# Row maximum as the bias of ScalarE's exponential, instead of a VectorE subtraction, in the last narrow attention

## What was changed

`BIASED` names the attentions in which the maximum goes to ScalarE as a bias. Before, it was empty; now it holds L3. There, VectorE's two 128x512 subtractions in each round give way to one 128x8 multiplication by -0.25, in place in `tiny`, and ScalarE reads the scores from PSUM in four instructions of 128x128 per half, one for each head with its own bias column. The semaphore of both halves is now the same one, `shift0` or `shift1`. L0, L2 and the self-attention stay as they are, and the lists of turns and their number do not change.

```diff
-BIASED = ()
+BIASED = ("L3",)
```

## The computation

```python
x = x + tanh(g_xattn[3]) * L3_xattn(layernorm(x), ctx, ctx, Wq, bq, Wk, bk, Wv, bv, Wo, bo)
...
# L3_xattn, for each head h, with head size 16
scores = q_h @ k_h.T                        # [128, 128]
p = softmax(scores * 16 ** -0.5, axis=-1)   # exp(0.25 * (s - max s)) / sum
out_h = p @ v_h
```

## Where the time went without the edit

| what | value |
|---|---|
| time, median of 3 runs | 2757.68 us (2757.0 to 2760.97) |
| the profiled execution, own time | 2766.47 us |
| the profiled execution, span | 2765.2 us |
| mean granted TensorE clock | 0.985 |
| TensorE matmul busy | 2572.4 us (93%) |
| VectorE busy | 2178.5 us (79%) |
| ScalarE busy | 1667.6 us (60%) |
| GpSimd busy | 1138.0 us (41%) |

### Profiler output for the unedited kernel

The page is one execution under the profiler, slowest core; times in us unless marked ns, Lnnn a source line. Parts: engine busy times, 40 slices in busy tenths (PEclk is TensorE's granted clock), DMA queues, the critical chain, the costliest instruction groups (busy, mean ns, idle before and its releaser), DMA issues.

```text
span 2765.2 us, 60903 instructions
## 1 busy us (share of the span) xinstructions
PE 2572.4 (93%) x23748; PEld 2107.8 (76%) x23748; DVE 2178.5 (79%) x4794; ACT 1667.6 (60%) x4537; POOL 1138.0 (41%) x1981
## 2 busy tenths in 40 slices
PE   6798989898899999898999999999999999999999
PEld 4686878677677877777788777788887778788777
DVE  6779697878688686977777677778878787878998
ACT  3575766666566666766566556556656565655544
POOL 2142323323433544334554454434333343435776
PEclk9899999999999999999999999999999999999999
DMA  5000000000011221100011221100000000000110
GB/s 190 5 19 14 19 11 18 17 13 21 13 44 43 72 71 47 32 15 22 15 55 49 70 79 40 38 25 20 9 27 22 13 22 17 24 3 24 35 33 26
DMA packets 84168, 92.15 MB, mean 33 GB/s; under 512 B 15332, under 2 KB 77288, under 8 KB 83880
## 3 DMA queue, kind: packets, MB, share of 16 engines
q1 hardware_dynamic: 75432, 59.91, 7.0%
q0 software_dynamic: 8448, 28.34, 3.5%
HBM read 65.36 MB, written 22.85 MB: 32 GB/s over the span
## 4 chain that ended last, share of the span: by engine, by line
PE 46%; DVE 34%; POOL 8%; ACT 6%; issue 4%; DMA 1%; SPq 0%; DVEq 0%; POOLq 0%; ACTq 0%
PE psum L377 10%; PE psum L353 9%; PE psum L346 8%; DVE tiny L730 5%; PE psum L403 5%; DVE big L738 4%; PE psum L415 2%; PE psum L370 2%; PE psum L532 2%; DVE big L817 2%; PE psum L360 2%; DVE big L821 2%; ACT big L1263 2%; DVE xn L711 2%; PE psum L367 2%
## 5 line engine op out<-in xcount | busy, mean ns | idle before, releaser
L377 PE MATMUL psum<-ident,big 128*128 128x128 f32 x2784 | 423.6, 283 | 38.8 <-ACT big L1219 16.2
L1219 ACT ACTIVATE big<-big 128x512 f32<-128x512 f32 x512 | 313.3, 630 | 206.7 <-DVE big L738 205.3
L377 PEld LDWEIGHTS psum<-ident,big 128*128 128x128 f32 x2784 | 316.5, 143 | 118.4 <-ACT big L1219 43.5
L1382 POOL TENSOR_SCALAR tiny<-mv 128x1 f32<-128x1 f32 x224 | 55.8, 249 | 735.4 <-DVE mv L701 733.3
L730 DVE TENSOR_REDUCE tiny<-psum 128x8 f32<-128x1024 f32 x256 | 312.4, 1220 | 46.9 <-PE psum L403 42.0
L738 DVE TENSOR_TENSOR big<-psum,tiny 128x512 f32<-128x512 f32 x512 | 329.9, 686 | 8.8
L403 PE MATMUL psum<-head_keys,small 64*128 64x256 f32 x2048 | 289.9, 403 | 29.8 <-ACT small L1174 11.2
L1399 POOL TENSOR_TENSOR head_keys<-big,head_rows 128x512 f32<-128x512 f32 x256 | 267.0, 1055 | 0.2
L403 PEld LDWEIGHTS psum<-head_keys,small 64*128 64x128 f32 x2048 | 186.0, 189 | 83.2 <-issue 57.8
L1424 POOL TENSOR_TENSOR big<-big,tiny 128x512 f32<-128x512 f32 x128 | 135.5, 1062 | 238.8 <-DVE tiny L773 238.2
L1263 ACT ACTIVATE big<-psum,tiny 128x128 f32<-128x128 f32 x512 | 181.8, 384 | 41.5 <-DVE tiny L768 41.2
(11 more groups left out here) (334 smaller groups left out, 6598.7 us busy)
## 6 DMA issues: line engine op xcount, KB each, us to landing
ctxT<-in_ctxT SPq DMA_DIRECT2D x64, 128.0 KB, 2.2
after_L_xattn<-x SPq DMA_DIRECT2D x64, 128.0 KB, 1.7
mixture_out<-spare SPq DMA_DIRECT2D x46, 128.0 KB, 1.8
x_in<-in_x SPq DMA_DIRECT2D x32, 128.0 KB, 2.2
mixture_in<-xn SPq DMA_DIRECT2D x32, 128.0 KB, 1.7
x_in<-after_L_xattn SPq DMA_DIRECT2D x32, 128.0 KB, 2.1
w_bits<-after_L_xattn SPq DMA_DIRECT2D x32, 128.0 KB, 2.1
spare<-in_L_w SPq DMA_DIRECT2D x2, 1024.0 KB, 6.5
```

Source lines behind the costliest of these rows:

```text
L377: last = pe.transpose(bank[:, k * P:(k + 1) * P], src[:, k * P:(k + 1) * P], identity)
L1219: last = act.activation(flat, flat, ACT.Exp, scale=DH ** -0.5)
```

## Forecast, written ahead of the run

TensorE was taken as the limit in the second half. It was to regain 11 us of idle time and lose some 3 us to late halves and queued evictions: minus 8 us, so 2750 us, range 2733 to 2773.

## On the chip

The kernel now needs 0.59% more time.

The changed kernel takes 2773.3 us (median; 2772.85 to 2775.9), the kernel before 2757.34 us beside it: ratio 1.0059, 95% interval 1.0044 to 1.0074. It is slower by 0.59%, some 16 us. The prediction was 2750 us, faster, with a range of 2733 to 2773 us: the change went the other way, and the measured time lies just above the range.

What follows compares the result with a forecast made beforehand.

Steps and rivals of the forecast that it cites:

- TensorE as the limit: Second half, where L3 runs: TensorE busy 95.68% is the limit, so only its idle 4.3%, about 55 us, can be won.
- The wait that was to be won: TensorE's idle time is partly a wait for the exponential, itself waiting for VectorE's subtraction: 105.2 us of ScalarE idle time.
- The work moved: L3: VectorE net minus 75 to 80 us; ScalarE plus 83 us, as 128 exponentials become 512 of 128x128.
- The price of a piece: A 128x128 exponential with bias on ScalarE takes 0.32 us back to back, so a half costs 1.28 us instead of 0.63.
- The tiny multiplication: 64 tiny multiplications added on VectorE, put at 0.1 to 0.2 us each with their wait.
- The gain from VectorE: VectorE's shorter turn starts other lanes' work up to 1.3 us earlier; TensorE regains a fifth of its idle time, 11 us.
- the price of ScalarE's time: TensorE loses some 3 us to late second halves and evictions queued behind the longer exponentials.
- The latency: After the maximum, first half ready at about 1.4 us (was 1.3), second at 2.7 (was 2.0); latency hardly gains.
- The way to the other side: Other lanes' PSUM copies queue behind L3's exponentials; TensorE waits 0.2 us more on 128 halves, VectorE wins nothing: 2780 us.

## Review

### Why the prediction was wrong

**The main cause.** The change moved work from VectorE to ScalarE, and ScalarE's added time cost more than VectorE's saved time brought. Since each head has its own bias column, ScalarE must run one 128x128 exponential for each head: four pieces at 0.278 us each, 1.11 us for half a round (four heads), where one 128x512 exponential without a bias took 0.63 us. With VectorE's savings kept and one biased 128x512 exponential per half put back, the kernel took 2751.21 us, 0.9968 of before; the changed kernel stands at 1.0059. The four pieces therefore cost 0.91%, 25 us, for 53 us more on ScalarE, and the rest of the change gained some 9 us. With VectorE's subtractions kept and the exponential split into four pieces without a bias, the kernel lost 9 us for 26 us more on ScalarE. So about half of ScalarE's added time comes from the split itself, and the other half goes with the bias column that each piece reads.

**TensorE as the limit: right.** It was busy 95.68% of the second half before and 95.36% after. The loss appears on TensorE: its transposes stood still 12.7 us for the exponentials of this attention in the changed kernel, 0.6 us with one exponential per half. Between the traces of these two kernels TensorE's idle time in all grew by 14.9 us and its busy time by 6.2 us.

**The wait that was to be won: small.** The forecast pointed to 105.2 us in which ScalarE idled until a subtraction was done. That was idle time of ScalarE, not of TensorE, and of all three narrow attentions of that stretch. Over the whole kernel, TensorE's transposes waited 16.2 us for the exponentials of the four narrow attentions before, and 14.4 us for those of the other three in the changed kernel, so an estimated 2 us belonged to the attention that was changed.

**The work moved: direction right, sizes too large.** Forecast were 75 to 80 us less on VectorE and 83 us more on ScalarE; the busy times changed by -62.6 and +55.7 us. The price of a piece, 0.32 us, came from bias instructions that ran in pairs. The first of a run overlaps with nothing ahead of it, so in runs of four or eight a piece costs less, 0.278 us. For VectorE, two subtractions in a row took 1.29 us and not twice 0.686 us. The tiny multiplication had been put at 0.1 to 0.2 us without a row; it took 0.171 us (median). An error that overstated ScalarE's work cannot be why its cost came out too small.

The Trainium skill, page "ScalarE: Activation LUTs", section "What ACT_TABLE_LOAD costs", puts an ACTIVATE with a bias column at about 280 ns + 0.833 ns per column, one with immediates at 186 ns + 0.833 ns, and the overlap of neighbours at about 93 ns. For 128 columns that makes an estimated 387 and 293 ns; the traces have medians of 391 ns with a bias column and 295 ns without. For 512 columns the estimates are 706 and 612 ns; the traces have 688 ns (with a bias, read from PSUM) and 630 ns (in place). So the fixed part, which a split pays four times, and the extra of a bias column are both visible here. The overlap came out larger for the biased pieces: they followed each other by 256 ns, which is 391 - 256 = 135 ns.

**The gain from VectorE: near in size, with luck.** Some 11 us were forecast, as a fifth of TensorE's idle time, a share that no row gave; with one exponential per half the kernel gained 9 us. VectorE did come free earlier: over the 64 rounds it started its next work for another lane or stage 0.33 us after the end of the maximum (median) instead of 1.24 us. When its turn was filled up again with 96 us of idle operations, and the exponentials came as early as without them, the time rose by 34 us over that kernel, so a longer turn of VectorE costs time at this place. These operations took longer than the subtractions had, so they do not give the exact worth of the shorter turn: 60 us saved brought 9 us, 0.15 us for each, and 96 us added cost 34 us, 0.35 us for each.

**The step that failed: the price of ScalarE's time.** The prediction allowed 3 us for late second halves and for copies queued behind longer exponentials, while ScalarE held only 6% of the chain that ended last and was busy 58% of the second half. The term measured 25 us. The share of the chain described the old kernel; with the longer exponentials ScalarE rose to 11% of it. Two things are behind the cost:
- *Occupancy.* With one exponential per half, and two idle copies of 0.53 us each put behind the second half, where they delay neither half, the kernel lost 13 us for 46 us of ScalarE time. ScalarE works through one fixed order, and copies out of PSUM that TensorE needs, of the same and of other lanes, stand behind. The copy of the first transposed half ended 1.28 us after its transpose instead of 0.79 us, and TensorE's waits for such copies, ahead of the products with the values, rose from 5.3 to 8.2 us. In the changed kernel the copy ended 1.30 us after the transpose, against 0.82 us before.
- *Lateness.* With one such idle copy ahead of each half instead, the loss was 19 us: some 6 us more for halves that were ready at 1.68 and 2.90 us after the maximum instead of 1.26 and 2.08. The intervals of these two kernels touch, so the 6 us are not secured. In the changed kernel the medians were 1.72 and 2.99 us, against 1.39 and 1.99 before.

Some 6 us of the 25 are left over between the kernel with an idle copy ahead of each half (1.0037) and the changed kernel (1.0059). ScalarE was 5 us busier there and the second half 0.09 us later, and the two intervals overlap, so whether the small instructions have a further cost stays open.

**The latency: right for a free ScalarE only, and not read to its end.** The forecast had the halves ready at 1.4 and 2.7 us and called that nearly no change. Where ScalarE was free when the maximum was ready, the first half did come after 1.4 us; the medians were 1.72 and 2.99 us. And the delay was not harmless: TensorE's transposes of the two halves ended 0.57 us apart before and 1.03 us apart now, since it stopped between them.

**The way to the other side** named in the prediction was: copies queued behind the exponentials, TensorE waiting 0.2 us more on each of 128 halves, and nothing won from VectorE. That adds up to 25.6 us and so to 2783 us, not the 2780 us given. 25 us is also what the four pieces cost, but the agreement is partly luck: the 0.2 us came from no row, and queued copies by themselves made an estimated 13 us of it. That nothing would be won from VectorE was wrong by 9 us, hence 2773 us.

### What to carry to other kernels

An engine that is busy 60% of the time and holds 6% of the chain is not free: here each microsecond added to ScalarE cost 0.3 to 0.5 us (13 us for 46 with idle copies, 25 us for 53 in the change itself). Nor is a microsecond saved worth as much as one added costs: the 60 us taken from VectorE brought 0.15 us each. When work moves between engines that both feed the limiting one through a fixed order, price what is added at least as high as what is saved until a trace says otherwise. Count also what the form of the work costs on its new engine: an operand for each head turned one instruction into four. And look whether results that used to arrive back to back now arrive apart, since the limiting engine then stops twice.

### What the runs showed of the hardware

Neighbouring 128x128 instructions of ScalarE follow each other at the same distance in a pair and in a long run. Eight biased exponentials from PSUM took 2.18 us at 391 ns each, that is (2.18 - 0.39) / 7 = 0.256 us from one to the next; a pair of bias instructions from PSUM in the kernel before took 0.64 us at 0.38 us each, 0.26 us from one to the next:

```profile
1940.19 0.64 ACT L1174 ACTIVATE small<-psum,w_L2bq 128x128 f32<-128x128 f32 x2
```

Operations of VectorE that only touched SBUF, two inputs of 128x384 each, had a median of 551 ns, but single ones took up to 2097 ns, while the subtractions that read PSUM stayed between 678 and 693 ns. Each of the 19 operations that took over 700 ns, of 192, overlapped in time with a two-input operation of GpSimd, as here, where three in a row took 3.03 us:

```profile
2206.75 1.04 POOL L1407 TENSOR_TENSOR head_keys<-big,head_rows 128x512 f32<-128x512 f32 x1
...
2207.73 3.03 DVE L741 TENSOR_TENSOR extra<-ident 128x384 f32<-128x384 f32 x3
...
2209.29 1.05 POOL L1407 TENSOR_TENSOR head_keys<-big,head_rows 128x512 f32<-128x512 f32 x1
```

This makes it likely that GpSimd's operations held VectorE's up. No run took them away, so it is not shown.
